# One copy of the hidden row, three taps a gate, and a new layout of the side work in a ConvLSTM row loop

## The chip, the cores and the metric

One Trainium2 chip, all 8 cores, each with its own two images of the batch of 16; nothing is exchanged. The metric is the device time in microseconds of the slowest core, as the median of several executions. Engines: PE is TensorE, ACT is ScalarE, DVE is VectorE, POOL is GpSimd, SP is SyncE, which here only issues DMAs.

## The reference

Four layers on an input of 16 images of 96 x 16 x 16, all in float32:

- a convolutional LSTM that walks down the 16 rows of an image. With x the row, `h = conv(x, w_i2s * mask)` (taps left and centre), `s = conv(hid, w_s2s, 3 taps) + h`, gates `o, f, i, g = sigmoid(s)`, `c = f*c + i*g`, `hid = o*tanh(c)`; hid has 48 channels, each gate too. Then `x = x + conv(hid, w_skip * mask) + b_skip`
- `x = x + R(groupnorm(x))`, with R two orthogonal 16 x 16 maps (products of 16 Householder reflections each) over width and height
- twice: layer norm, 6-head attention over 256 tokens, residual; layer norm, a mixture of 4 experts (2 kept per token), residual.

## The kernel before

The program is written out by hand, one instruction stream per engine, tied by semaphores; each engine runs its stream in order. Lines are those of the kernel before.

**The row loop.** For row r, TensorE does `hidden_gates(r)` (L540): it waits for hid of row r, then does the products of the four gates, in the pairs G, F and I, O, on top of what `input_gates(r)` has put into the same PSUM banks a row earlier. The tile `hid` (L109) holds two copies of the hidden row: partitions 0 to 47, and partitions 64 to 111 one column shifted. So one product with 112 rows of weights does two taps, and two products a gate (L548 and L551) do three. A float32 product stands in the trace as two records. ScalarE then does the sigmoids (L358, L362, L364), VectorE the product with the old cell (L1071) and a scan that adds the two terms (L1074), ScalarE tanh (L366), VectorE hid = o * tanh twice, once per copy (L1086, L1088). These are the semaphores `hid_first` and `hid_done`, and TensorE waits for both.

**Beside the chain.** TensorE puts input gates of the next row, a skip product for finished rows (`skip`, L556, by `SKIP_ROWS`), parts of the next layer (`transpose_image`, `select_rows`, `map_sums`, `mix`) and idle products (`keep_warm`, L512: 128 x 512 on zeros, L515) behind the hidden gates. VectorE calls `beside_gates(r)` (L1021) ahead of row r's L1071: Householder steps by `REFL_PLAN` (`reflect_dot` L969, `reflect_add` L974), additions of skip products to the image (`add_skip` L980), low parts of weights for two-part products (`low_part` L994), the spatial map (L998), sums (L1004, L1007), and the second layer's bias parts (`round_b2` L1012, `split_b2` L1017). ScalarE rounds the weights to their high parts (L352) behind tanh in rows 3 to 13, and copies the selected reflection rows (L374, row 11) and the transposed image (L344).

**Behind the loop** come the last skip additions and statistics for the group norm (L985, L1101 to L1111), its power on GpSimd (L304), the mix, tokens (L659), layer norm statistics (L1129 to L1136), the power (L310), `norm_apply` (L1141), transposes (L665), and attention; the heads of the first image are divided in `normalise_heads` (L1172). `low_part(0, 0, ...)` must be done before the first projection, `low_part(0, 1, ...)` and the bias parts before the first experts.

```python
for q in pair:
    mm(gate_out(r, q), ws[:, 1, q, :], hid[:, r, :, 2:W + 2], ...)
for q in pair:
    last = mm(gate_out(r, q), ws[:, 0, q, :], hid[:, r, :, 0:W], ...)
```

SP issues the loads in this order: LSTM weights in two pieces, constants, attention and expert weights of layer 0 and of layer 1; ScalarE's queue loads the image and the reflection vectors.

## Time and profile before

| | |
|---|---|
| median of 3 executions | 153.85 us (153.37 to 153.88) |
| the profiled execution's own time | 153.77 us |
| its span on the slowest core (3) | 152.0 us; other cores 150.6 to 151.3 us |
| mean granted TensorE clock | core 3 0.996, all others 1.000; in the 40 slices of the span only the last is under 9 tenths |
| busy share | PE 94%, PEld (weight loads) 78%, DVE 61%, ACT 54%, POOL 13% |
| chain that ended last, by engine | PE 73%, DVE 16%, ACT 5%, issue 3% |
| idle products (L515) | 113, 36.5 us of PE |

All rows are of core 3. A timeline gives for each piece its start from the span's start, its length, engine, line, operation, tiles (out<-in), shapes and count; in brackets the idle time of the engine before it and what ended it. Matmuls are pipelined, so that their pieces overlap: the distance from start to start is the time they take of the engine. The row loop runs to about 44 us, the stage up to attention to about 52 us.

### The profile page before, as it was taken

To read this page: it belongs to the slowest core of one execution; us is meant where nothing else is said; L and a number is where in the kernel's file an instruction comes from. 1 tells how busy PE (TensorE), PEld (TensorE's weight loads), DVE (VectorE), ACT (ScalarE), POOL (GpSimd) and SP (SyncE) were. 2 spreads that over 40 slices of the span, in tenths; PEclk is the share of its full clock that TensorE was granted. 3 is DMA by queue.
4 is the path that set the end of the run, shared out by engine and by line. 5 is a ranking of instruction groups with operands and counts; after the bars stand their busy time and mean duration, and the time that the engine had idled before them with its cause. 6 is when DMAs were issued, how large, how long until landed. Compare 5 with 4: busy or idle time off the path is not lost.

```text
span 152.0 us, 3843 instructions; the slowest of 8 cores (150.6 to 152.0 us)
## 1 busy us (share of the span) xinstructions
PE 142.6 (94%) x1509; PEld 117.9 (78%) x1509; DVE 92.9 (61%) x366; ACT 82.3 (54%) x225; POOL 19.9 (13%) x40
## 2 busy tenths in 40 slices
PE   6999899999789799999999999999999899999991
PEld 5667567778466478876789999988677678999990
DVE  3147887877778769743238857796277413853711
ACT  3033556675477375747545545856662754564541
POOL 7612000000001300001040141000000104014000
PEclk9999999999999999999999999999999999999998
DMA  5999950000000000000000000000000000000001
GB/s 142 204 299 306 335 192 0 6 0 4 0 4 2 0 0 0 4 0 4 0 0 0 4 0 2 0 4 2 0 0 4 0 0 0 4 0 0 4 0 52
DMA packets 1377, 6.01 MB, mean 40 GB/s; under 512 B 176, under 2 KB 400, under 8 KB 1104
## 3 DMA queue, kind: packets, MB, share of 16 engines
q1 hardware_dynamic: 1200, 5.54, 12.2%
q10 hardware_dynamic: 160, 0.23, 0.7%
q8 instruction: 12, 0.20, 0.5%
q14 instruction: 5, 0.04, 0.1%
HBM read 5.57 MB, written 0.20 MB: 38 GB/s over the span
## 4 chain that ended last, share of the span: by engine, by line
PE 73%; DVE 16%; ACT 5%; issue 3%; POOL 0%; DVEq 0%
PE psum L832 13%; PE psum L515 13%; PE psum L813 5%; PE psum L767 4%; PE psum L817 4%; PE psum L814 4%; DVE i_cell L1074 2%; PE psum L742 2%; PE psum L676 2%; PE psum L680 2%; PE psum L758 2%; ACT cell_tanh L366 2%; PE psum L706 2%; PE psum L751 2%; DVE i_kept L1071 2%
## 5 line engine op out<-in xcount | busy, mean ns | idle before, releaser
L515 PE MATMUL psum<-idle 128*128 128x512 f32 (+1 forms) x113 | 36.5, 446 | 1.2 <-DVE idle L954 1.2
L448 ACT ACTIVATE act_h<-psum,ffn_w 128x256 f32<-128x256 f32 x48 | 22.5, 473 | 18.1 <-PE psum L817 18.1
L832 PE MATMUL psum<-ffn_w,act_h 128*128 128x96 f32 x192 | 27.9, 271 | 0.0
L832 PEld LDWEIGHTS psum<-ffn_w,act_h 128*128 128x128 f32 x192 | 25.0, 191 | 0.1
L515 PEld LDWEIGHTS psum<-idle 128*128 128x128 f32 x113 | 20.7, 205 | 5.0 <-DVE idle L954 1.2
L813 PE MATMUL psum<-xh,w_high 128*128 128x256 f32 x48 | 17.3, 361 | 0.2
L817 PE MATMUL psum<-xl,w_high 128*128 128x256 f32 x48 | 13.8, 288 | 0.0
L310 POOL TENSOR_TENSOR ln_rstd<-ln_var,half_neg 128x2 f32<-128x2 f32 x8 | 5.6, 698 | 61.1 <-DVE ln_var L1136 61.0
L814 PE MATMUL psum<-xh,w_low 128*128 128x256 f32 x48 | 13.5, 280 | 0.0
L416 ACT ACTIVATE neg_high<-psum,const 112x256 fp32r<-112x256 f32 x24 | 9.8, 472 | 4.9 <-PE psum L680 4.8
L431 ACT ACTIVATE probs_T<-psum 128x384 f32<-128x384 f32 x24 | 10.1, 492 | 3.9 <-PE psum L758 3.9
L1159 DVE TENSOR_REDUCE blk_max<-psum 128x6 f32<-128x768 f32 x12 | 11.3, 953 | 1.2 <-PE psum L715 1.0
L548 PEld LDWEIGHTS psum<-hid,lstm_w 112*48 112x48 f32 x120 | 5.6, 123 | 8.0 <-DVE hid L1086 6.9
L1240 DVE SCALAR_TENSOR_TENSOR tok<-psum,gate,tok 128x96 f32<-128x96 f32 x28 | 7.6, 313 | 5.7 <-PE psum L832 5.4
L1152 DVE TENSOR_TENSOR qk_split<-psum,neg_high 112x512 fp32r<-112x512 f32 x12 | 8.3, 690 | 4.2 <-ACT neg_high L416 4.0
L358 ACT ACTIVATE zero_gf<-psum 112x32 f32<-112x32 f32 x16 | 3.2, 199 | 13.4 <-PE psum L551 9.3
L813 PEld LDWEIGHTS psum<-xh,w_high 128*128 128x128 f32 x48 | 9.2, 191 | 1.5 <-issue 1.4
L817 PEld LDWEIGHTS psum<-xl,w_high 128*128 128x128 f32 x48 | 9.0, 188 | 0.3
L814 PEld LDWEIGHTS psum<-xh,w_low 128*128 128x128 f32 x48 | 9.2, 191 | 0.0
L316 POOL TENSOR_TENSOR g_exp<-euler,g_diff 128x8 f32<-128x8 f32 x4 | 6.5, 1636 | 19.3 <-DVE g_diff L1203 19.3
L548 PE MATMUL psum<-hid,lstm_w 112*48 112x32 f32 x120 | 6.9, 212 | 2.2 <-DVE hid L1088 2.0
L366 ACT ACTIVATE cell_tanh<-i_cell 48x32 f32<-48x32 f32 x16 | 3.6, 227 | 7.5 <-DVE i_cell L1074 7.5
(177 smaller groups left out, 308.6 us busy)
## 6 DMA issues: line engine op xcount, KB each, us to landing
ffn_w<-in_ffn SPq DMA_DIRECT2D x2, 1544.0 KB, 16.4
att_w<-in_att SPq DMA_DIRECT2D x2, 432.0 KB, 11.9
const<-in_const SPq DMA_DIRECT2D x1, 761.5 KB, 8.4
lstm_w<-in_lstm SPq DMA_DIRECT2D x1, 252.4 KB, 6.9
lstm_w<-in_lstm SPq DMA_DIRECT2D x1, 252.0 KB, 3.8
image<-in_x ACTq DMA_DIRECT2D x1, 192.0 KB, 4.0
out<-out_sb SPq DMA_DIRECT2D x2, 96.0 KB, 1.7
vecs<-in_vecs ACTq DMA_DIRECT2D x1, 34.0 KB, 6.7
```

The source lines that it names most:

```text
L416: last = nc.scalar.activation(neg_high[:, b, j % 2, a, :], own_bank(b, QK[j])[0:GM, a * T:(a + 1) * T], ACT.Copy, scale=neg)
L431: nc.scalar.activation(probs_T[:, b, h, :], own_bank(b, SCORES[h // 2][h % 2])[:, 0:3 * HALF], ACT.Exp, scale=QK_SCALE[l]).then_inc(exp_do ...
L448: nc.scalar.activation(act_h[:, b, i % 3, :], own_bank(b, HIDDEN[i % 2])[:, 0:T], ACT.Gelu, bias=part(ffn_w[l], FFN_AT, "b1")[:, i:i + 1]) ...
L515: mm(bank[at][:, 0:n], idle[:, 0:HALF], idle[:, 0:n], start=True, stop=True)
L548: mm(gate_out(r, q), ws[:, 1, q, :], hid[:, r, :, 2:W + 2], start=False, stop=False, skip_group_check=True)
L813: mm(out, w1_high[l][:, w], xh[:, cols], start=True, stop=False)
L814: mm(out, w1_low[l][:, w], xh[:, cols], start=False, stop=False)
L817: mm(out, w1_high[l][:, w], xl[:, cols], start=False, stop=True).then_inc(h_mm[b], 1)
L832: last = mm(out[:, t, :], act_h[:, b, i % 3, t * HALF:(t + 1) * HALF], part(ffn_w[l], FFN_AT, "w2")[:, i * C:(i + 1) * C], start=False, st ...
L1152: tt(qk_split[:, b, j, :, :].rearrange("p a t -> p (a t)"), own_bank(b, QK[j])[0:GM, :], neg_high[:, b, j % 2, :, :].rearrange("p a t -> p ...
L1159: nc.vector.tensor_reduce(blk_max[:, b, 2 * j:2 * j + 2, :], pair, AX.X, ALU.max).then_inc(s_max[b], 1)
L1240: last = stt((last_tok if final else tok)[:, at, :], out[:, t, :], gate_scalar[:, at, e, :], tok[:, at, :], ALU.mult, ALU.add)
```

## The change

Hid is written once (partitions 0 to 47), and each gate gets three products, one a tap. The products still run over 112 rows of weights; rows that no tap uses meet zeros. The middle tap's weights go into a tile of their own, `ws_mid`, by two more DMAs on SP's queue (its rows from 48 up are loaded from a block of the weights that is zero); TensorE waits for them before row 1. In the rows, skip products and their additions are grouped otherwise (`SKIP_ROWS`, `ADD_ROWS`), two reflections stand in each of rows 3 to 10, select, transposes, map sums and mix move to rows 11 to 14, and the number of idle products is in `IDLE_ROWS` (3 in most rows in place of 4). Three low parts and two casts move behind the loop, and `split_b2` moves into the attention of layer 0.

```diff
@@ -39,8 +39,9 @@
 GN_EPS, LN_EPS = 1e-5, 1e-5
 QK_SCALE = (D ** -0.5, C ** -0.5)
 ROWS = 128
-SKIP_ROWS = ((0, 4), (4, 8), (8, 11), (11, 15), (15, 16))
-STAT_ROWS = ((0, 11), (11, 15), (15, 16))
+SKIP_ROWS = ((0, 8), (8, 12), (12, 15), (15, 16))
+ADD_ROWS = (11, 13)
+STAT_ROWS = ((0, 12), (12, 15), (15, 16))
 _LSTM = [("wi", 2 * NGATE * FEAT), ("mi", NGATE * FEAT), ("ws", 2 * NGATE * FEAT), ("wskip", C), ("mskip", C), ("bskip", 1)]
@@ -86,6 +87,7 @@
         lstm_w = sb("lstm_w", [GM, LSTM_N])
+        ws_mid = sb("ws_mid", [GM, NGATE, FEAT])
         const = sb("const", [128, CONST_N])
         att_w = [sb(f"att_w{l}", [ROWS, ATT_N]) for l in range(LAYERS)]
         ffn_w = [sb(f"ffn_w{l}", [128, FFN_N]) for l in range(LAYERS)]
@@ -101,6 +103,7 @@
         tri = part(const, CONST_AT, "tri").rearrange("p (e j) -> p e j", e=NE)
         wi = part(lstm_w, LSTM_AT, "wi", slice(0, C)).rearrange("p (t q m) -> p t q m", t=2, q=NGATE)
         ws = part(lstm_w, LSTM_AT, "ws").rearrange("p (t q m) -> p t q m", t=2, q=NGATE)
+        taps = (ws[:, 0, :, :], ws_mid[:], ws[:, 1, :, :])
         wskip = part(lstm_w, LSTM_AT, "wskip")
         bskip = part(lstm_w, LSTM_AT, "bskip", slice(0, C))
@@ -189,13 +192,13 @@
         gate = sb("gate", [128, TILES, NE])
...
@@ -227,7 +230,8 @@
         MASKED_W = 2
         SETUP_N = 17
         REFL_STEPS = 5 + 2 * H
-        REFL_PLAN = (None, None, None, (0, 3), (3, 6), (6, 8), (8, 10), (10, 12), (12, 14), (14, 16)) + (None,) * 6
+        IDLE_ROWS = (0,) + (3,) * 7 + (2, 3, 3, 1, 1, 2, 2, 3)
+        REFL_PLAN = (None,) * 3 + tuple((j, j + 2) for j in range(0, H, 2)) + (None,) * 5
         GATE_STEPS = 13
         ROUND_ROWS = ((3, 6), (9, 11))
         ATT_CUTS = (0, QKV // 2, QKV)
@@ -262,6 +266,11 @@
         def _(sp):
             sp.dma_start(lstm_w[:, 0:LSTM_FIRST], lstm_d[:, 0:LSTM_FIRST]).then_inc(lstm_first, 16)
             sp.dma_start(lstm_w[:, LSTM_FIRST:], lstm_d[:, LSTM_FIRST:]).then_inc(lstm_loaded, 16)
+            first, end = LSTM_AT["ws"]
+            middle = (first + end) // 2
+
+            for rows, source in ((slice(0, FEAT), lstm_d[G1:GM, first:middle]), (slice(FEAT, GM), lstm_d[FEAT:GM, middle:end])):
+                sp.dma_start(ws_mid[rows, :, :].rearrange("p q m -> p (q m)"), source).then_inc(ws_loaded, 16)
             sp.dma_start(const[:, :], const_d).then_inc(const_loaded, 16)
             for l in range(LAYERS):
                 sp.dma_start(att_w[l][:, :], att_d[l]).then_inc(att_loaded[l], 16)
@@ -373,7 +382,7 @@
                     act.wait_ge(refl_mm, 1)
                     nc.scalar.activation(refl_rows[:].rearrange("p k w -> p (k w)"), bank[REFL_BANK][:, 0:3 * W], ACT.Copy
                                          ).then_inc(refl_copied, 1)
-                if r == 10:
+                if r == 12:
                     copy_image(0)
             load_table(1, ACT.Exp)
             copy_image(1)
@@ -542,21 +551,18 @@
                 for pair in ((G, F), (I, O)):
                     if G in pair:
-                        pe.wait_ge(hid_first, r)
                         pe.wait_ge(hid_done, r)
-                    for q in pair:
-                        mm(gate_out(r, q), ws[:, 1, q, :], hid[:, r, :, 2:W + 2], start=False, stop=False,
-                           skip_group_check=True)
-                    for q in pair:
-                        last = mm(gate_out(r, q), ws[:, 0, q, :], hid[:, r, :, 0:W], start=False, stop=True,
-                                  skip_group_check=True)
-                        if q != G:
-                            last.then_inc((gf_mm, gf_mm, i_mm, o_mm)[q], 1)
+                    for tap in range(3):
+                        for q in pair:
+                            last = mm(gate_out(r, q), taps[tap][:, q, :], hid[:, r, :, tap:tap + W], start=False, stop=tap == 2,
+                                      skip_group_check=True)
+                            if tap == 2 and q != G:
+                                last.then_inc((gf_mm, gf_mm, i_mm, o_mm)[q], 1)
             def skip(g):
                 r0, r1 = SKIP_ROWS[g]
-                pe.wait_ge(hid_first, r1)
+                pe.wait_ge(hid_done, r1)
                 if g >= 2:
                     pe.wait_ge(skip_add, g - 1)
                 mm(bank[SKIP_BANK[g % 2]][0:C, 0:(r1 - r0) * BW].rearrange("c (b h w) -> c h b w", h=r1 - r0, b=B), wskip,
@@ -568,15 +574,15 @@
                               image[:, b, 8 * k:8 * (k + 1), :].rearrange("c h w -> c (h w)"), ident[0:C, 0:C])
 ...
@@ -609,6 +615,7 @@
             keep_warm(7, 3)
             pe.wait_ge(hid_zeroed, HID_ZEROS)
             pe.wait_ge(lstm_loaded, 16)
+            pe.wait_ge(ws_loaded, 16 * 2)
             for r in range(1, H):
                 hidden_gates(r)
                 if r + 1 < H:
@@ -617,29 +624,19 @@
                     if SKIP_ROWS[g][1] == r:
                         pe.wait_ge(masked_w, MASKED_W)
                         skip(g)
-                if r == 9:
-                    pe.wait_ge(skip_add, 2)
+                if r == 11:
+
+                    pe.wait_ge(refl_step, REFL_STEPS)
                     pe.wait_ge(const_loaded, 16)
+                    for k in range(3):
+                        select_rows(k)
+                if r == 12:
+                    pe.wait_ge(skip_add, 1)
                     transpose_image(0)
-                if r == 10:
-
-                    pe.wait_ge(refl_step, REFL_STEPS)
-                    select_rows(0)
-                    select_rows(1)
-                if r == 11:
-                    select_rows(2)
-                if r == 12:
                     map_sums()
-                if r in (12, 13):
-                    mix(0, 1, (r - 12) * HALF, HALF)
-                if r in (14, 15):
-                    mix(0, 0, (r - 14) * HALF, HALF)
-                if r < 10:
-                    keep_warm(7, 4)
-                elif r < 15:
-                    keep_warm(5, 3)
-                else:
-                    keep_warm(gf_bank(14), 3)
+                if r in (13, 14):
+                    mix(0, 14 - r)
+                keep_warm(7 if r < 11 else 5 if r == 11 else 4 if r < 15 else gf_bank(14), IDLE_ROWS[r])
             skip(len(SKIP_ROWS) - 1)
             keep_warm(2, 2)
             pe.wait_ge(skip_add, len(SKIP_ROWS))
@@ -1035,33 +1032,23 @@
                         reflect_add(j)
                     reflect_dot(end - 1)
-                for g in range(len(SKIP_ROWS) - 2):
-                    if SKIP_ROWS[g][1] == r - 1:
-                        add_skip(g)
-                if r == 10:
-                    low_part(0, 0, 0)
-                    dve.wait_ge(setup, SETUP_N)
-                    copy(ones_r[:], ones_r[:].bitcast(F32)).then_inc(b2_done, 1)
-                    dve.wait_ge(const_loaded, 16)
-                    round_b2(0)
+                if r in ADD_ROWS:
+                    add_skip(ADD_ROWS.index(r))
                 if r == 11:
                     low_part(0, 0, 1)
-                    low_part(0, 1, 0)
                 if r == 12:
                     spatial_map(0)
                     spatial_map(1)
                 if r == 13:
-                    low_part(0, 1, 1)
                     separate_sums()
+                if r == 14:
+                    low_part(0, 0, 0)
+                    dve.wait_ge(setup, SETUP_N)
+                    copy(ones_r[:], ones_r[:].bitcast(F32)).then_inc(b2_done, 1)
                 if r == 15:
-                    low_part(0, 1, 2)
-                    split_b2(1)
-                if r == 14:
-                    dve.wait_ge(skip_add, 3)
+                    dve.wait_ge(skip_add, 2)
                     image_stats(0, 0)
                     image_stats(0, 1).then_inc(gn_part, 1)
-                    round_b2(1)
-                    split_b2(0)
             dve.wait_ge(hid_zeroed, HID_ZEROS)
             for r in range(H):
@@ -1083,13 +1070,12 @@
                 dve.wait_ge(tanh_done, r + 1)
                 o = out_gate[G1:GM, :].rearrange("m (b w) -> m b w", b=B)
                 c_tanh = cell_tanh[G1:GM, :].rearrange("m (b w) -> m b w", b=B)
-                tt(hid[0:FEAT, r + 1, :, 1:W + 1], o, c_tanh, ALU.mult).then_inc(hid_first, 1)
-                if r + 1 < H:
-                    tt(hid[G1:GM, r + 1, :, 0:W], o, c_tanh, ALU.mult).then_inc(hid_done, 1)
+                tt(hid[0:FEAT, r + 1, :, 1:W + 1], o, c_tanh, ALU.mult).then_inc(hid_done, 1)
             dve.wait_ge(skip_add, len(SKIP_ROWS) - 1)
             for b in range(B):
                 last = image_stats(1, b)
             last.then_inc(gn_part, 1)
+            low_part(0, 1, 0)
             add_skip(len(SKIP_ROWS) - 1)
             dve.wait_ge(skip_add, len(SKIP_ROWS))
             for b in range(B):
@@ -1100,6 +1086,7 @@
             for b in range(B):
                 last = nc.vector.bn_aggr(gn_mv[:, b, :], gn_stats[:, b, :, :].rearrange("c k s -> c (k s)"))
             last.then_inc(gn_step, 1)
+            low_part(0, 1, 1)
             dve.wait_ge(gn_mm, 1)
             tt(gn_dev[:], gn_mv[:, :, 0], bank[GN_BANK][0:C, 0:B], ALU.subtract)
             ts(gn_neg_mean[:], bank[GN_BANK][0:C, 0:B], -1.0, None, ALU.mult).then_inc(gn_step, 1)
@@ -1107,6 +1094,8 @@
             for b in range(B):
                 last = stt(gn_square[:, b:b + 1], gn_dev[:, b:b + 1], gn_dev[:, b:b + 1], gn_mv[:, b, 1:2], ALU.mult, ALU.add)
             last.then_inc(gn_step, 1)
+            round_b2(0)
+            round_b2(1)
             dve.wait_ge(gn_mm, 2)
             ts(gn_var[:], bank[GN_BANK][0:C, 0:B], GN_EPS, None, ALU.add).then_inc(gn_step, 1)
@@ -1245,6 +1234,7 @@
                 dve.wait_ge(y_added[b], NE * (l + 1))
                 norm_stats(2 * (l + 1), b)
+            low_part(0, 1, 2)
             for b in range(B):
                 dve.wait_ge(mix_tr, b + 1)
                 norm_stats(0, b)
@@ -1272,6 +1262,8 @@
                     reduce_scores(l, 1, 1)
                     reduce_scores(l, 1, 2)
                     make_shift(l, 1)
+                    split_b2(0)
+                    split_b2(1)
                     normalise_heads(l, 0)
                 else:
                     split_tokens(first, 1)
```

## Rows read from the trace of the kernel before

**Rows 1.** Timeline of one row of the loop, all engines: start us, us, engine line operation.
```profile
11.39 0.19 DVE L1088 TENSOR_TENSOR hid<-out_gate,cell_tanh 48x32 f32<-48x32 f32 x1
...
11.72 0.28 PE L548 MATMUL psum<-hid,lstm_w 112*48 112x32 f32 x4
...
11.80 0.29 PE L551 MATMUL psum<-hid,lstm_w 112*48 112x32 f32 x4
...
12.13 0.20 ACT L358 ACTIVATE zero_gf<-psum 112x32 f32<-112x32 f32 x1 [0.99 <-PE psum L551]
...
12.36 0.19 DVE L1071 TENSOR_TENSOR i_kept<-zero_gf,i_cell 48x32 f32<-48x32 f32 x1
...
12.56 1.19 PE L515 MATMUL psum<-idle 128*128 128x512 f32 x4
...
13.23 0.19 DVE L1086 TENSOR_TENSOR hid<-out_gate,cell_tanh 48x32 f32<-48x32 f32 x1 [0.29 <-ACT cell_tanh L366]
13.45 0.19 DVE L1088 TENSOR_TENSOR hid<-out_gate,cell_tanh 48x32 f32<-48x32 f32 x1
```

**Rows 2.** Timeline of VectorE in the loop.
```profile
10.30 0.19 DVE L1071 TENSOR_TENSOR i_kept<-zero_gf,i_cell 48x32 f32<-48x32 f32 x1 [1.22 <-ACT zero_gf L358]
...
20.79 0.16 DVE L969 SCALAR_TENSOR_TENSOR refl_prod<-refl,vecs 32x16 f32<-32x16 f32 x1
...
21.35 0.07 DVE L969 DVE_READ_ACCUMULATOR refl_prod<-refl,vecs 32x1 f32 x1
...
29.23 0.69 DVE L994 TENSOR_TENSOR qkv_low<-att_w,qkv_high 128x512 fp32r<-128x512 f32 x1
29.84 0.22 DVE L1044 CAST ones_r<-ones_r 128x128 fp32r<-128x128 f32 x1
...
32.45 0.19 DVE L1071 TENSOR_TENSOR i_kept<-zero_gf,i_cell 48x32 f32<-48x32 f32 x1
...
34.21 0.76 DVE L998 TENSOR_TENSOR spatial<-refl_rows 128x256 f32<-128x256 f32 x2
35.00 0.19 DVE L1071 TENSOR_TENSOR i_kept<-zero_gf,i_cell 48x32 f32<-48x32 f32 x1
...
42.69 0.19 DVE L1071 TENSOR_TENSOR i_kept<-zero_gf,i_cell 48x32 f32<-48x32 f32 x1
```

**Rows 3.** Timeline of TensorE in the loop, rows 8 to 10.
```profile
25.03 0.28 PE L548 MATMUL psum<-hid,lstm_w 112*48 112x32 f32 x4
...
27.20 0.28 PE L548 MATMUL psum<-hid,lstm_w 112*48 112x32 f32 x4
...
30.19 0.61 PE L585 MATMUL psum<-refl,const 32*128 32x16 f32 x4
```

**Rows 4.** Timeline of VectorE from the loop's last write on; in brackets the idle time before.
```profile
43.67 0.19 DVE L1086 TENSOR_TENSOR hid<-out_gate,cell_tanh 48x32 f32<-48x32 f32 x1
...
44.31 0.25 DVE L980 SCALAR_TENSOR_TENSOR image<-psum,lstm_w,image 96x32 f32<-96x32 f32 x1
...
46.65 0.16 DVE L1111 TENSOR_SCALAR gn_var<-psum 96x2 f32<-96x2 f32 x1 [0.42 <-PE psum L653]
...
67.61 0.23 DVE L1172 RECIPROCAL den<-psum 128x12 f32<-128x12 f32 x1 [1.65 <-PE psum L777]
```

**Rows 5.** Groups of VectorE by form, 9.6 to 44 us: count, busy us, mean ns.
```profile
L1017 DVE SCALAR_TENSOR_TENSOR b_split<-b_high,const,ffn_w 2x384 fp32r<-2x384 f32 x2 | 1.2, 603 | 0.0
...
L1012 DVE CAST b_high<-ffn_w 2x384 fp32r<-2x384 f32 x2 | 0.7, 336 | 0.0
```

**Rows 6.** Timeline of TensorE at the start: idle products, and row 1's first product.
```profile
1.19 5.49 PE L515 MATMUL psum<-idle 128*128 128x256 f32 x13 [1.19 <-DVE idle L954]
...
9.65 0.28 PE L548 MATMUL psum<-hid,lstm_w 112*48 112x32 f32 x4
```

**Rows 7.** Timeline of SP's queue: the issue of the constants.
```profile
1.64 0.42 SPq L265 DMA_DIRECT2D const<-in_const  x1
```

**Rows 8.** The page's DMA issues: count, KB, us from issue to landing.
```profile
const<-in_const SPq DMA_DIRECT2D x1, 761.5 KB, 8.4
```

More of the change, by code:

```diff
@@ L189, in build @@
         gate = sb("gate", [128, TILES, NE])
-        lstm_first, lstm_loaded, x_loaded, const_loaded, vec_loaded = (sem(n) for n in (
-            "lstm_first", "lstm_loaded", "x_loaded", "const_loaded", "vec_loaded"))
+        lstm_first, lstm_loaded, ws_loaded, x_loaded, const_loaded, vec_loaded = (sem(n) for n in (
+            "lstm_first", "lstm_loaded", "ws_loaded", "x_loaded", "const_loaded", "vec_loaded"))
         att_loaded = [sem(f"att_loaded{l}") for l in range(LAYERS)]
@@ L196, in build @@
         hid_zeroed, idle_set, masked_w, setup = (sem(n) for n in ("hid_zeroed", "idle_set", "masked_w", "setup"))
-        gf_mm, i_mm, o_mm, gf_done, i_done, o_done, kept_done, cell_done, tanh_done, hid_first, hid_done = (sem(n) for n in (
-            "gf_mm", "i_mm", "o_mm", "gf_done", "i_done", "o_done", "kept_done", "cell_done", "tanh_done", "hid_first", "hid_done"))
+        gf_mm, i_mm, o_mm, gf_done, i_done, o_done, kept_done, cell_done, tanh_done, hid_done = (sem(n) for n in (
+            "gf_mm", "i_mm", "o_mm", "gf_done", "i_done", "o_done", "kept_done", "cell_done", "tanh_done", "hid_done"))
         skip_mm, skip_add = sem("skip_mm"), sem("skip_add")
@@ L569, in transpose_image, with mix @@
                 last.then_inc(img_tr, 1)
-            def mix(k, b, at=0, n=T):
+            def mix(k, b):
                 pe.wait_ge(img_copied, k + 1)
@@ L577, in mix @@
                     pe.wait_ge(ones_copied, 1)
-                last = mm(bank[MIX_BANK[b]][0:C, at:at + n], image_T[:, k, b, :], spatial[:, k, at:at + n],
-                          start=k == 0 and at == 0, stop=k == TB - 1, skip_group_check=True)
+                last = mm(bank[MIX_BANK[b]][0:C, 0:T], image_T[:, k, b, :], spatial[:, k, :],
+                          start=k == 0, stop=k == TB - 1, skip_group_check=True)
                 if k == TB - 1:
```

## The prediction

> **What bounds the kernel now.** I read the page's busy times first: TensorE is busy in 94% of the span, which proves little, since idle products fill its gaps. The chain of waits says more: in the first 44 us it runs row by row through TensorE, ScalarE and VectorE, so I went through the timeline of that stretch, one engine after the other. One row is a loop of dependent steps [rows 1]. From the first hidden product (11.72) to ScalarE's gate (12.13) it is 0.41; to the product with the old cell (12.36) 0.23; to the first write of hid (13.23) 0.87 through scan and tanh; to the second write (13.45) 0.22; and the next product starts 0.33 after a second write starts, as 11.39 to 11.72 shows. The sum is 2.06 to 2.07, the shortest row there is. TensorE's own work in it is 0.84 of products and 1.19 for four idle ones, 2.03: it is just covered.
>
> VectorE has a window in each row, from the end of the second write to the next product with the cell: 2.06 - 0.87 - 0.22 - 0.22 = 0.76. Side work that fits costs nothing; what doesn't makes the row longer. Two reflections fit: in one such row dots begin at 20.79 and end by 21.42 [rows 2]. Three don't, nor two with a skip addition, nor the long weight parts. So the 14 steps from row 1's product with the cell (10.30) to row 15's (42.69) take 32.39 [rows 2], not 14 x 2.065 = 28.91: 3.5 us is side work that overflows.
>
> **The change, row by row.** Hid is written once: -0.22. The third tap adds two products ahead of the gate: two products (four records) take 0.08 to 0.09, from 11.72 to 11.80 [rows 1]: +0.09. A covered row is then 2.065 - 0.22 + 0.09 = 1.935. The window becomes 1.935 - 0.87 - 0.22 = 0.85, wider. The input product (I) waits for four more records, 0.09, of which ScalarE's order takes nothing: its result is needed 0.5 after the gate starts. Three taps for I and O put 0.18 on TensorE, which has 0.84 + 0.18 + 3/4 x 1.19 = 1.91 of work: covered, by a hair.
>
> Rows 2 to 7 then carry nothing or two reflections: 1.935 each. Row 8 the same, but its TensorE work has the skip product of 256 columns and two idle products. The old row with 128 columns and four took 2.17, from 25.03 to 27.20, TensorE-bound [rows 3]; with +0.18 for taps, +0.11 for 128 columns more (two records at the upper clock level, 2.4 GHz) and two idle products less (0.43 to 0.60) it is 1.86 to 2.03. I take 2.0 for the step to row 9: the shorter saving, as the idle ones' 1.19 includes the last one's drain. Rows 10 and 11: 1.94. Row 11's window holds the 256-column skip addition and a 256-column weight part, 0.76 for two such operations [rows 2]. The three row selections now stand together in row 11 on TensorE; two took up to 0.61 [rows 3], three some 0.85, with one idle product: about 2.25 of work.
>
> **Row 12 gains nothing.** The map's two products wait for ScalarE's copy of the rows, which stands behind a weight rounding behind tanh; that order is unchanged, and so is the distance from row 11's cell product (32.45) over the map (34.21) to row 12's (35.00): 2.55 [rows 2]. The wider window and TensorE's 2.25 lie inside it. On TensorE row 12 gets the transposes of the image too, and ScalarE their copy behind a rounding: about 0.63 + 0.33, which ends just when the gate of row 13 is due, so I price it at nothing, at most 0.1. Row 13: a 128-column addition, the sums' copy and product, about 1.0 against 0.85: 2.10. Row 14: 0.61 for a 512-column part (29.23 to 29.84) [rows 2] and the cast's 0.22 fit: 1.95. Row 15: two statistics, 0.6: 1.94. The 14 steps: 7 x 1.935 + 2.0 + 1.94 + 1.94 + 2.55 + 2.10 + 1.95 + 1.94 = 27.97, against 32.39. That is -4.4, and +0.1 since row 1 gets its third tap too: **-4.3**.
>
> **What is given back behind the loop.** There VectorE is itself the chain. (a) The 256-column part ahead of the last skip addition: that began at 44.31, 0.64 after hid's last write (43.67), right behind TensorE's product [rows 4]. The part ends later than that product: +0.2, between 0 and 0.42. (b) The next part stands in a wait for the group product, like the 0.42 before gn_var [rows 4]: nothing, at most 0.1. (c) Two casts of 2 x 384 at 0.34 each [rows 5] in the wait of 0.42: +0.2, between 0.1 and 0.26. (d) The 512-column part ahead of the token statistics, where VectorE comes straight from the mix and waits for next to nothing in the chain: +0.6, between 0.5 and 0.69. It delays both images' statistics, the GpSimd powers and TensorE's transposes behind them. Together **+1.0**. (e) The two splits, 0.60 each [rows 5], go into the wait of 1.65 before the first heads' reciprocal [rows 4]: nothing; without that cover 1.2.
>
> VectorE's operations overlap: the one at 29.23 lasts 0.69, the next starts 0.61 after it [rows 2], and I have taken 0.61. The Trainium skill (VectorE: DVE Perf Modes, The DRAIN you can't avoid) says that the next one doesn't start until the pipe is empty; by that the give-back would be 0.42 + 0.26 + 0.69, some 1.4, and the kernel 150.9. The row speaks against it.
>
> **The new loads.** Two DMAs of 37 and 49 KB go ahead of the constants on SP's queue, in 768-byte pieces, and TensorE waits for both before row 1; the whole loop is queued behind that wait. Row 1 started at 9.65, behind idle products [rows 6]. The constants, next in the same queue, were issued at 1.64 [rows 7] and landed 8.4 later, at 10.04 [rows 8]; that bounds the new ones from above: 10.04 + 0.3 for their bytes gives row 1 0.7 us late. From below nothing. I take nothing, as they are a ninth of the constants' size. All later loads are issued 0.9 us later; the constants are used in row 11, the rest in row 3 or later.
>
> **Sum.** -4.3 + 1.0 = -3.3. The profiled execution took 153.77 (span 152.0), 0.08 below the median of 153.85: 150.5.
>
> **Rivals.** (A) The forecast, 149.8 to 151.2: 0.60. (B) TensorE becomes the bound of every plain row: 0.18 more product time with 0.03 of room; should it need the old 2.07 a row, 11 rows lose 0.13 each, 1.4: 151.9. For it: 2.03 of 2.06 was full before; against it: idle products end with a drain which the next product overlaps. 0.15. (C) The weights land late: +0.7, 151.2. For it: the queue is full by then; against it: size and place. 0.10. (D) Operations don't overlap as in rule or row, 150.9: 0.08. (E) Less is given back, since the parts find gaps: 149.6: 0.03. (F) Slower than before: fewer idle products, and the tail up to the first transposes 1 us longer with the same number of them, let TensorE's clock fall to 1.2 GHz. At the start it was there: 13 idle products in 5.49, 0.42 each, where four took 1.19 [rows 1, 6], a factor of 1.4. It costs 0.4 us for each us of TensorE-bound work, so from 8 us of it on the change is lost; with 10 us it is 154.5. Against it: in the attention behind it TensorE is dense, and no fall of the granted clock is on record in the old loop, whose longer rows leave TensorE idle too. 0.04.
>
> **Numbers.** 0.5%, about what a measurement can tell, is 0.77 us. Slower is F; within 0.5% are B and C with every upper bound, 0.03; faster 0.93. The range leaves out F and the far ends: 149.5 to 152.0.
>
> **What would show it.** Right: plain rows of 1.93 to 1.95 between cell products, about 2.55 from row 11 to 12, the last hid near 39.4 instead of 43.67, and some 1.0 more from there to the first transposed tokens. Wrong: rows of 2.05 with TensorE never waiting (B); a DMA releasing row 1 (C); a row 12 that is shorter; a heads' reciprocal that no longer waits; a granted clock below 0.99.

## The result and the profile after

After: 165.18 us, the median of 4 runs (163.48 to 166.92). Before, beside it: 153.87 (153.37 to 154.04, 4 runs). The ratio is 1.064, 95% interval [1.060, 1.069]: 6.4% slower (7.3% by the medians), where 150.5 was forecast. The effect looks much like a disturbance from outside (a few cores at a lower clock), and the ratios leave out runs that look so; medians and ranges here are over all runs. The kernel before ran 60 times beside the experiments, at 153.39 to 154.36, never with a core below 0.995 of full clock; so the lower clock belongs to the changed kernels.

The spans of the cores come first (the profiled run, 163.48 us):

```profile
core 2: 160.6 us, clock 0.915
core 3: 148.6 us, clock 0.998
core 4: 149.8 us, clock 0.998
core 5: 161.7 us, clock 0.916
```

Two cores take 11 to 12 us more than the rest, at a lower granted clock. The other six end at 148.6 to 149.9, where those of before ended at 150.6 to 152.0. In the other runs it is core 0 alone, or cores 3, 5, 6, or 2, 3, 6, 7. So the change does two things: cores that keep their clock end earlier, and some cores lose it. The page of core 5 shows where (40 slices of 4.04 us; then the idle products):

```profile
PE   7998869999999977999999999999999999999992
PEclk9999996555555999999999999999999999999999
DMA  5999920000000000000000000000000000000001
PE 87%; DVE 5%; issue 3%; ACT 2%; POOL 1%; DVEq 0%; POOLq 0%
L524 PE MATMUL psum<-idle 128*128 128x512 f32 (+1 forms) x97 | 36.7, 497 | 1.2 <-DVE idle L951 1.2
```

From slice 7 to 13 TensorE has half its clock. The chain is TensorE's for 87% instead of 73%. The idle products are fewer (97 instead of 113) and take as long in sum as before. TensorE's timeline on core 5, rows 6 to 9:

```profile
22.57 0.26 PE L541 MATMUL psum<-image,lstm_w 96*48 96x32 f32 x4
22.66 0.25 PE L543 MATMUL psum<-image,lstm_w 96*48 96x30 f32 x2
24.24 0.27 PE L543 MATMUL psum<-image,lstm_w 96*48 96x30 f32 x2 [1.32 <-issue]
24.44 0.96 PE L524 MATMUL psum<-idle 128*128 128x512 f32 x3
...
28.78 0.38 PE L557 MATMUL psum<-hid,lstm_w 112*48 112x32 f32 x4
...
30.52 1.65 PE L524 MATMUL psum<-idle 128*128 128x512 f32 x3
32.10 0.38 PE L557 MATMUL psum<-hid,lstm_w 112*48 112x32 f32 x4
```

and the granted clock there (per stretch of 1 us; the number behind the engines' busy shares):

```profile
24.00:25.00 1.00, 0.76 (x4) 0.65 (x5) 0.26 (x3) 0.06 (x1) 0.00 (x0) 1.00 0.00 0
25.00:26.00 1.00, 1.00 (x26) 0.67 (x24) 0.00 (x0) 0.16 (x1) 0.00 (x0) 0.84 0.06 16
26.00:27.00 1.00, 1.00 (x25) 0.94 (x22) 0.64 (x3) 0.59 (x4) 0.00 (x0) 0.50 0.00 0
...
52.00:53.00 1.00, 1.00 (x5) 0.81 (x5) 0.87 (x5) 0.85 (x3) 0.00 (x0) 0.51 0.00 0
```

TensorE stops for 1.32 us in the middle of a set of four records, with nothing to wait for ("issue"). 1.4 us after it goes on, its clock falls from 2.4 to 1.2 GHz and stays there until 53.0, 27.3 us. Rows then take 3.32 (28.78 to 32.10) instead of 1.92: three idle products take 1.65 instead of 0.96. Every core has such a stop, most have two, always at the same instructions: the last input products of row 4 (0.15 to 0.97 us) and row 7 (0.51 to 1.61). Before has none.

Not every long stop brings the clock down. Of the three longest in row 7, those of core 2 (1.61) and core 5 did; core 4 kept 2.4 GHz behind this one:

```profile
23.69 0.27 PE L543 MATMUL psum<-image,lstm_w 96*48 96x30 f32 x2 [1.33 <-issue]
```

Core 3 had a short stop in each of these rows and no fall. VectorE there answers to [rows 2, 4]:

```profile
11.30 0.19 DVE L1058 TENSOR_TENSOR i_kept<-zero_gf,i_cell 48x32 f32<-48x32 f32 x1
...
13.62 0.19 DVE L1058 TENSOR_TENSOR i_kept<-zero_gf,i_cell 48x32 f32<-48x32 f32 x1
...
30.17 0.19 DVE L1058 TENSOR_TENSOR i_kept<-zero_gf,i_cell 48x32 f32<-48x32 f32 x1
...
32.72 0.19 DVE L1058 TENSOR_TENSOR i_kept<-zero_gf,i_cell 48x32 f32<-48x32 f32 x1
...
39.71 0.19 DVE L1073 TENSOR_TENSOR hid<-out_gate,cell_tanh 48x32 f32<-48x32 f32 x1
...
40.49 0.24 DVE L977 SCALAR_TENSOR_TENSOR image<-psum,lstm_w,image 96x32 f32<-96x32 f32 x1
...
42.86 0.14 DVE L1100 TENSOR_SCALAR gn_var<-psum 96x2 f32<-96x2 f32 x1
...
44.69 0.68 DVE L991 TENSOR_TENSOR w_low<-ffn_w,w_high 128x512 fp32r<-128x512 f32 x1
45.29 0.42 DVE L1118 BATCH_NORM_STATS2 ln_st<-psum 128x6 f32<-128x96 f32 x2
```

The last hid is at 39.71 instead of 43.67. The 14 steps between cell products (9.39 to 38.76) take 29.37; the forecast had 27.97. They are 1.91, **2.32**, 1.92, **2.16**, 1.92, 1.91, **2.69**, 2.09, 1.92, 1.94, 2.55, 2.03, 1.95, 2.06. The second is a matter of its own, on all eight cores (here core 0):

```profile
11.40 0.61 POOL L308 TENSOR_TENSOR refl_vecs<-vecs,refl_coef 32x256 f32<-32x256 f32 x1
11.41 0.74 DVE L1061 TENSOR_TENSOR_SCAN i_cell<-zero_gf,i_kept 48x64 f32<-48x64 f32 x1
```

A scan takes 0.28 elsewhere. Beside GpSimd's 0.61 it takes 0.74, and the row is 0.4 longer.

### The profile page after: what moved, and what is told of

Its sections match the earlier page's. It is cut to its first block, busy times and chain, and to the rows that moved or that the text cites. A ratio compares the mean times of both kernels' runs of the same rounds, so it can differ in the third digit from the quotient of the medians.

```text
span 161.7 us, 4007 instructions; the slowest of 8 cores (148.6 to 161.7 us)
## 1 busy us (share of the span) xinstructions
PE 151.9 (94%) x1607; PEld 126.0 (78%) x1607; DVE 90.3 (56%) x350; ACT 83.1 (51%) x225; POOL 19.9 (12%) x40
## 4 chain that ended last, share of the span: by engine, by line
PE 87%; DVE 5%; issue 3%; ACT 2%; POOL 1%; DVEq 0%; POOLq 0%
PE psum L524 17%; PE psum L829 12%; PE psum L557 8%; PE psum L810 5%; PE psum L764 4%; PE psum L814 4%; PE psum L811 3%; PE psum L543 3%; PE psum L541 2%; PE psum L739 2%; PE psum L673 2%; PE psum L677 2%; PE psum L755 2%; PE psum L703 2%; PE psum L748 2%
## 5 line engine op out<-in xcount | busy, mean ns | idle before, releaser
L524 PEld LDWEIGHTS psum<-idle 128*128 128x128 f32 x97 | 20.0, 228 | 5.4 <-DVE idle L951 1.2
L557 PEld LDWEIGHTS psum<-hid,lstm_w 112*48 112x48 f32 x240 | 11.8, 156 | 7.5 <-issue 5.2
L557 PE MATMUL psum<-hid,lstm_w 112*48 112x32 f32 x240 | 14.3, 241 | 0.3 <-DVE hid L1073 0.3
L1058 DVE TENSOR_TENSOR i_kept<-zero_gf,i_cell 48x32 f32<-48x32 f32 x16 | 3.0, 188 | 15.8 <-ACT zero_gf L367 15.6
L543 PE MATMUL psum<-image,lstm_w 96*48 96x30 f32 x128 | 9.1, 233 | 2.3 <-issue 2.3
L543 PEld LDWEIGHTS psum<-image,lstm_w 96*48 96x48 f32 x128 | 7.4, 156 | 2.5 <-issue 2.5
## 6 DMA issues: line engine op xcount, KB each, us to landing
att_w<-in_att SPq DMA_DIRECT2D x2, 432.0 KB, 11.9
```

The source lines that it names most:

```text
L524: mm(bank[at][:, 0:n], idle[:, 0:HALF], idle[:, 0:n], start=True, stop=True)
L543: last = mm(gate_out(r, q)[:, :, 1:W], wi[:, 0, q, :], x[:, :, 0:W - 1], start=False, stop=False, skip_group_check=True)
L557: last = mm(gate_out(r, q), taps[tap][:, q, :], hid[:, r, :, tap:tap + W], start=False, stop=tap == 2, skip_group_check=True)
```

## The experiments

All times in us. "Fell": runs in which some core had a mean granted clock under 0.98. Shorter falls are not counted there; one of 3.4 us leaves the mean at 0.989.

| kernel | median (range), runs | ratio to before | fell |
|---|---|---|---|
| after | 165.18 (163.48 to 166.92), 4 | 1.064 | 4 of 4 |
| e1_gated | 151.14 (150.28 to 155.88), 4 | 0.981 [0.976, 0.986] | 1 of 4 |
| e2_idle4 | 154.28 (153.62 to 161.54), 10 | 1.004 [1.001, 1.007] | 1 of 10 |
| e3_taps | 153.40 (153.06 to 154.37), 10 | 0.999 [0.997, 1.001] | 0 of 10 |
| e5_side | 165.07 (164.22 to 166.93), 4 | 1.069 [1.066, 1.072] | 4 of 4 |
| e7_gated_pool | 150.15 (149.95 to 159.43), 4 | 0.977 [0.975, 0.978] | 1 of 4 |
| e8_gated_two | 153.63 (150.04 to 155.62), 6 | 0.978 [0.976, 0.980] | 4 of 6 |
| e6_mended | 167.33 (152.04 to 169.67), 12 | 0.996 [0.993, 0.998] | 8 of 12 |
| e9_before_gated | 154.45 (153.75 to 160.44), 6 | 1.003 [1.001, 1.005] | 2 of 6 |
| **e10_round12** | **150.13** (150.00 to 150.32), 4 | **0.976** [0.975, 0.978] | 0 of 4 |
| e11_round12_two | 150.02 (149.17 to 159.40), 6 | 0.974 [0.971, 0.977] | 2 of 6 |
| e12_code | 174.18 (156.11 to 174.76), 4 | none | 3 of 4 |
| e13_pause1 | 153.95 (153.62 to 154.28), 10 | 1.001 [0.999, 1.002] | 0 of 10 |
| e14_pause2 | 160.41 (159.73 to 170.65), 6 | none | 6 of 6 |
| e15_before_idle | 163.21 (154.73 to 164.67), 4 | none | 4 of 4 |
| e16_idle_pause2 | 162.54 (160.53 to 164.74), 4 | 1.044 [1.042, 1.047] | 4 of 4 |

Where a kernel falls, its median says more than its ratio.

**Are the stops late code, and do they cost the clock?**

```diff
 for l in range(LAYERS):
+    if l:
+        sp.wait_ge(ffn_loaded[l - 1], 16)
     sp.dma_start(att_w[l][:, :], att_d[l])...
+    sp.wait_ge(att_loaded[l], 16)
     sp.dma_start(ffn_w[l][:, :], ffn_d[l])...
```

> The changed kernel, but SP issues each of the four large loads only when the one before has landed, so that little stands in the DMA queues. Theory (code): TensorE's two stops in rows 4 and 7 (0.15 to 0.97 and 0.51 to 1.61 us, in the middle of a row of input products, on issue) are waits for its own code, a 16 KB packet queued behind the weight loads; they open the gap after which the clock falls. Then both stops shrink below 0.3 us on every core, no core shows a clock below 0.99, and the time is 148 to 151 us. Rival (idle products): the clock falls because a row has three in place of four; then it still falls on some core and the time stays at 160 to 167 us, whatever the stops do.

With one big load in flight at a time no core of the profiled run stops in mid-row, and 14 us are back: 151.14. The DMA view shows why. Code comes as packets of 16 KB on queues of its own; on core 5 of the changed kernel, from 21 to 22 us:

```profile
q1 hardware_dynamic: 25, 0.16, 38.2%
q8 instruction: 1, 0.02, 5.7%
q14 instruction: 1, 0.01, 2.5%
```

The packet of queue 8 started at 21.9, and TensorE went on at 24.24; the one before started at 14.5, and it went on at 16.94. (The smaller one of queue 14 has none like it near the stop in row 4.) On all eight cores a stop ends 2.2 to 2.4 us after such a packet starts, and 3.2 after it on core 2, where the packet took 1.76 instead of some 0.9. On each core that shows both stops (0, 1, 4, 5, 6), exactly 256 TensorE instructions, 128 weight loads and 128 products, start between the ends of the two. In e1_gated the same packets start 1.8 to 5.0 us earlier, core by core; on core 0 at 10.8 and 17.4 instead of 14.0 and 20.8. The Trainium skill (Runtime: NRT & Kernel Launch, Instruction fetch mechanics) has the code refilled in 16 KiB blocks of 256 instructions. The packets and the distance of the stops agree. The Trainium skill's section also calls the fetch mostly hidden; in this kernel it wasn't, as the 1.32 us show.

One core of the profiled run of e1_gated had a short fall all the same:

```profile
33.75 0.28 PE L560 MATMUL psum<-hid,lstm_w 112*48 112x32 f32 x4 [0.85 <-DVE hid L1076]
```

There the last load was late, ScalarE's weight rounding waited for it ahead of row 12's gates (step 3.45 instead of 2.55), and the clock was down from 34.9 to 38.3. The run of 155.88 has no trace.

**Which part of the change?** Three kernels: after with four idle products a row again (e2); before with one hid write, three taps and three idle products in rows 1 to 9 (e3); after with two writes and two products a gate, so the new layout and idle numbers alone (e5).

```diff
-IDLE_ROWS = (0,) + (3,) * 7 + (2, 3, 3, 1, 1, 2, 2, 3)
+IDLE_ROWS = (0,) + (4,) * 7 + (3, 4, 4, 2, 2, 3, 3, 3)
```

> The changed kernel with one idle product more in rows 1 to 14. Theory (code): the stops stay, since the rows' code is no shorter; rows 1 to 10 become TensorE-bound at 2.13 in place of 1.92, and the clock still falls on some core, 160 us or more. Rival (idle products): no core falls, and the time is 151 to 153 us.

> The kernel before with hid written once and three taps alone, three idle products in rows 1 to 9, side work where it was. By the terms of the prediction plain rows take 1.92, the others 0.22 less, together about 2.5 us less. Theory (code): a row has 86 instructions in place of 72 on TensorE, so stops of 0.2 us or more appear in rows 4 to 8, and the clock may fall on some core (then 160 us). If the side work's layout alone is behind the fall: 151 to 152 us and a clock of 1.0.

> The changed kernel with two writes of hid and two products a gate as before: the layout of the side work and of the idle products alone. A plain row is 2.06. Overflow that goes: 2.2 us; given back behind the loop: 1.0; together 152 to 153 us. Theory (code): rows have 70 instructions and take 2.06, so the stops are under 0.3 us and the clock stays at 1.0. Rival (idle products): the clock falls as in the changed kernel, 160 us or more.

e2: rows are TensorE-bound at 2.14, stops of up to 1.05 remain on seven cores, and yet only one run of ten falls: 154.28. That is neither the 160 of the theory nor the 151 to 153 of the rival: one idle product more a row mostly holds the clock, and costs the gain. e3 has stops up to 1.04 and no core under 0.98 (the lowest mean is 0.984), but also no gain (0.999): its row 3 takes 2.67, row 8 up to 3.14. e5, of which the theory expected no fall, falls like the change. In its profiled run core 0 fell at a stop of 2.01, three others stopped for about 1.0 and kept their clock, and core 4 fell at 32.7, where the rows have one or two idle products, with no wait above 0.27 anywhere in its loop. Cores 3, 4 and 7 also fell for 3.4 us between 51 and 57 us, behind the loop. So hid and taps need not be there for a fall; the new layout with its idle numbers does it. Whether e3 was spared by its idle numbers or by its stops being shorter than the change's 1.61 isn't shown.

**The old kernel with the parts alone.** e9 is before with the gated loads, e12 before with its four idle products of 512 columns cut into twelve of 170 (88 TensorE instructions a row instead of 72, weight loads and products together; the change has 86).

```diff
-keep_warm(7, 4)
+keep_warm(7, 12, 170)
```

> The kernel before with the gated loads alone. It has no stops in rows 4 and 7 and a clock of 1.0, so the gating should bring it nothing: theory 153.6 to 154.0, within 0.2% of before, with at most a longer row 11 or 12 on a few cores where ScalarE waits for the last load (then up to 1 us more, 154.5). Rival: the loads at full rate slow the old loop too (through the queues or the instruction fetch), and it gains 0.5 us or more; then part of the gated version's gain over the change is not the clock.

> The kernel before, with the four idle products of 512 columns in rows 1 to 9 cut into twelve of 170: the same columns, but TensorE has 88 instructions a row instead of 72, as many as in the changed kernel (86). Theory: more code per us is what makes the fetch of TensorE's instructions late while the weights load; TensorE then stops mid-row for 0.3 us or more on some cores in rows 3 to 7, which the kernel before never does, and the time grows by 0.3 to 1.5 us, more where a core's clock falls. Rival: the stops come from where the loads stand in the queues (they are issued 0.9 us later in the change), not from the amount of code: no stop, 153.5 to 154.2 as before.

e9 missed: gating brings the old kernel nothing (153.75 to 154.55 in the runs without a fall), but on one core the code came late even so (packet at 18.2, on the others 12.5 to 16.6), and it fell too:

```profile
20.45 0.19 PE L535 MATMUL psum<-image,lstm_w 96*48 96x32 f32 x1 [1.72 <-issue]
...
21.00:22.00 1.00, 1.00 (x3) 0.80 (x4) 0.00 (x0) 0.00 (x0) 0.00 (x0) 0.57 0.14 14
```

e12: stops of 0.23 to 0.51 in row 4 on four cores of the profiled run, as theory had it, and in three of four runs one or two cores at 0.86 to 0.87 and 174 us. That more instructions a row bring such stops into the old kernel is shown. That the stops also brought those three runs down is not, as the profiled run kept its clock and the cut idle products are themselves another load on TensorE. That more code is needed is refuted: e15 below has fewer instructions a row and stops too.

**A stop by hand, and the idle numbers, in the old kernel.** e13 and e14 make TensorE wait ahead of row 10 for one or two tiny loads, when weights and fetches are over. e15 takes the change's idle numbers alone, e16 both.

```diff
+for n in range(PAUSES):
+    sp.wait_ge(cell_done, 10)
+    sp.dma_start(pause_to[:, :], vecs_d[0:1, 0:16]).then_inc(paused, 16)
+    sp.wait_ge(paused, 16 * (n + 1))
...
+if r == 10:
+    pe.wait_ge(paused, 16 * PAUSES)
```

> The kernel before, with one stop made by hand: TensorE waits ahead of row 10's hidden products, at some 26 us, for a tiny load that SP issues after row 9's cell product. It stops TensorE about 1 to 1.5 us longer than otherwise; loads and code are done with by then. Theory (a stop of TensorE alone brings the clock down, whatever the layout and the idle products): granted clock 0.5 on several cores from about a us after the stop, rows of 3.4 us for 10 us or longer, 158 or more. Rival 1: a stop of this length costs its own length, 1.0 to 1.5 us, and no clock: 154.8 to 155.4; then it takes a longer stop or fewer idle products as well.

> The kernel before with the stop by hand made of two tiny loads, one after the other (one stopped TensorE for only 0.36 to 0.47 us and cost nothing). The stop ahead of row 10's hidden products should now be 1.7 to 2.1 us, as long as the longest that the changed layout had. Theory (a stop of this length alone brings the clock down, also in the old layout with its four idle products): the granted clock goes to 0.5 on most cores within a us of it and stays there for 4 to 25 us; 157 to 165. Rival: it costs its length only, 155.2 to 156, clock 0.98 or more: then few idle products or a place in the row are needed too.

> The kernel before with the changed kernel's number of idle products alone (3 in rows 1 to 7, 2, 3, 3, 1, 1, 2, 2, 3 behind), nothing else changed. Theory: with fewer instructions a row and no new code there is no stop, and fewer idle products alone bring no clock down: 153.3 to 153.9, clocks of 0.995 or more. Rival: the lower number of idle products alone lets the clock fall, as the layout experiment suggested on the core that fell without a stop: 157 or more in part of the runs.

> Both: the kernel before with the fewer idle products and the stop of two tiny loads ahead of row 10. Theory (the stop starts the fall, the number of idle products decides how long it lasts): more cores fall than with four idle products and the stop, and they stay at 0.5 longer, since rows 11 to 14 are full at the lower clock even with one or two idle products; 158 to 166. Rival (either is harmless, or the idle products play no part): the same time as with the stop and the old number.

e13's stop was too short to tell (0.32 to 0.47). Two loads gave 1.46 to 1.63 in the profiled run, on cores 3 and 7 of e14:

```profile
29.95 0.28 PE L557 MATMUL psum<-hid,lstm_w 112*48 112x32 f32 x4 [1.62 <-DMA pause_to<-in_vecs]
...
32.00:33.00 1.00, 1.00 (x16) 0.52 (x14) 0.68 (x2) 0.33 (x1) 0.00 (x0) 0.50 0.00 0
```

```profile
30.71 0.28 PE L557 MATMUL psum<-hid,lstm_w 112*48 112x32 f32 x4 [1.63 <-DMA pause_to<-in_vecs]
...
32.00:33.00 1.00, 1.00 (x7) 0.57 (x6) 0.71 (x3) 0.95 (x3) 0.00 (x0) 1.00 0.00 0
```

Core 3 fell for 17 us, core 7 not at all, from the same stop: it is a matter of chance at this length (26 of 48 cores over the six runs). With the fewer idle products (e16; stops of 1.77 to 2.11, as the row before is idle longer) all eight fall in every run, in the profiled one for 17 to 20 us. Since these stops are longer too, e16 doesn't tell apart the length of the stop and the number of idle products. And e15, which was expected harmless, falls without a stop by hand: core 3

```profile
35.30 0.30 PE L548 MATMUL psum<-hid,lstm_w 112*48 112x32 f32 x4 [0.64 <-DVE hid L1088]
...
35.00:36.00 1.00, 0.70 (x21) 0.73 (x22) 0.94 (x4) 0.57 (x2) 0.00 (x0) 0.71 0.00 0
36.00:37.00 1.00, 1.00 (x21) 0.94 (x18) 0.63 (x3) 0.59 (x3) 0.00 (x0) 0.50 0.00 0
```

ahead of row 13, behind two rows with one idle product each. Cores 6 and 7 fell for 3.4 us in the wait of 1.05 ahead of the last row. The other cores had the same waits and kept their clock; cores 2 and 4, whose code came late and stopped them for 0.62 and 1.00 in row 5, are among these. The rival is right here: fewer idle products alone can bring the clock down. The theory "it takes a stop" falls. Either can do it and neither always does. What made the long falls in e15's other runs (162.35 to 164.67), which have no trace, isn't known.

**Mends.** e7 is e1_gated with GpSimd's operation held back until row 3's cell is done; e8 is e1_gated with two idle products in rows 1 to 10; e6 has two loads in flight, GpSimd's wait, and 2, 3, 3, 3 idle products in rows 11 to 14.

```diff
 pool.wait_ge(refl_start, 1)
+pool.wait_ge(cell_done, 3)
```

> This is the gated version (each large weight load is issued when the one before has landed, no stops of TensorE in rows 4 and 7) with one wait more: GpSimd starts the reflection vectors after row 3's cell, so that none of its operations of 0.6 us lies on VectorE's scan of row 3. Theory: the step from row 2's to row 3's cell product (2.30 to 2.32 on seven of eight cores) falls to 1.92, the scan there takes 0.28 instead of 0.75, and no other scan grows as long as GpSimd's operations start behind it; the time falls by up to 0.4 us, to about 150.7. Rival 1: the long step comes from something that only coincides with GpSimd's work, and stays at 2.3. Rival 2: the GpSimd operations, now a row later, fall on another scan, and the same 0.4 is lost one or two rows later; time unchanged at 151.1.

> The gated version with two idle products instead of three in rows 1 to 10 (rows 11 to 15 unchanged). It leaves TensorE idle for some 0.3 us more in each row, spread evenly, with no stop. Theory (it takes a stop as well as few idle products to bring the clock down): steps stay at 1.91 to 1.92 in rows 1 to 8, granted clocks stay at 0.99 or more but for the cores with a long row 12, time 150.8 to 152. Rival (the share of idle time alone brings it down): the granted clock falls to 0.5 on several cores within rows 2 to 8 with no stop ahead of it, steps go to 2.8 or more there, time 158 or more.

> The changed kernel with three mends: of the large loads at most two are in flight (att 0 and ffn 0 at once, att 1 when att 0 has landed, ffn 1 when ffn 0 has), GpSimd's vectors wait for row 3's cell, and rows 11 to 14 have 2, 3, 3, 3 idle products instead of 1, 1, 2, 2. Theory: two in flight bring the last load earlier than one does, so that ScalarE's rounding in row 11 waits no more and row 12 is 2.55 on every core; the instruction packets pass between the loads, stops are below 0.3 us; granted clock 0.99 or more on all cores; time 149.9 to 150.5, which is what was forecast for the change itself. Rival 1: with 1.5 MB ahead of them the instruction packets come late, TensorE stops 0.5 us or more in row 4 or 7 again and some core falls to 0.5: 155 or more in part of the runs. Rival 2: the added idle products delay rows 11 to 14 by 0.2 each: 151 to 151.5.

In e7 the scan is back at 0.28 and the operation meets the next write of hid instead (core 0):

```profile
11.70 0.61 POOL L312 TENSOR_TENSOR refl_vecs<-vecs,refl_coef 32x256 f32<-32x256 f32 x1 [0.57 <-DVE i_cell L1065]
11.81 0.55 DVE L1077 TENSOR_TENSOR hid<-out_gate,cell_tanh 48x32 f32<-48x32 f32 x1 [0.29 <-ACT cell_tanh L379]
```

0.55 instead of 0.19: the step is 2.21 on all eight cores, where the theory had 1.92 and the second rival, which was right in kind, 2.3. In e8, with no such wait but other timing, GpSimd's operation starts 0.1 after VectorE's scan (core 0: 11.30 and 11.20), the scan keeps its 0.28, and the step is 1.85 on all eight cores. So the cause is the overlap, when VectorE's operation starts while GpSimd's runs, and it holds for the scan and for the write of hid. The Trainium skill (SBUF — State Buffer, SBUF: two separate sides) has a GpSimd operation and a VectorE one with two SBUF inputs lock each other out. Both that grew have two. The scan began 0.01 after GpSimd and took 0.46 more, the write 0.11 after and 0.36 more, less than a full wait of 0.60 and 0.50; GpSimd's times are rough in this profile.

e8's rows were expected at 1.91 and took 1.85: TensorE with three idle products had bound them. Four of its six runs fell and took 153.0 to 155.6 instead of 150.0 and 150.5. In the profiled run row 12 takes up to 4.28 for the late load, and no core fell there, with waits of up to 1.04. e6 missed widely: with 2 MB in flight TensorE stops in row 4 for 0.26 to 1.53 us on seven cores, and the core with the 1.53 is down for 41 us. e7's run of 159.43, with five cores under 0.99, has no trace.

**The version that keeps the gain.**

```diff
-ROUND_ROWS = ((3, 6), (9, 11))
+ROUND_ROWS = ((3, 6), (9, 12))
```

> The gated version with GpSimd's wait, and ScalarE rounds the second layer's feed-forward weights in rows 12 to 14 instead of 11 to 13, so that it doesn't wait for the last gated load ahead of row 12's gates. Theory: the long row 12 (2.8 to 4.3 us on one to three cores of a run) was that wait; with it gone row 12 is 2.55 on every core, TensorE stops nowhere, no core's granted clock falls, and every run lies at 149.8 to 150.4. That is the change's own gain without its stops. Rival: the last load lands later than 33 us on some core, or the clock falls for want of idle products in rows 12 to 15 anyway: some runs at 152 or more.

> The same with two idle products instead of three in rows 1 to 10. Theory: rows 1 to 7 and 9 take 1.85 instead of 1.92 (with three idle products TensorE was what bound them), 0.5 us less in all: 149.3 to 149.9, the clock stays at 1.0. Rival: TensorE, idle a fifth of the time, falls to 1.2 GHz in part of the runs: 153 or more. If every run is as fast as this, the number of idle products by itself did not cost the changed kernel its clock.

e10, that is e7 with the last rounding a row later, has no mid-row stop in its profiled run, no core below 0.995 in any, and all four runs within 0.32 us: 150.13, 2.4% faster than before. e11, with two idle products in rows 1 to 10, gains up to 0.9 more and falls in two of six runs (159.4, 159.2), which have no trace. Four runs are few: that e10 never falls, and that the third idle product is what keeps it up, isn't shown.

## Why the prediction was wrong

**The step that failed is (F), the clock**, which stood at a chance of 0.04 and at nothing in the sum. Three things in it were wrong.

- Its chance. The argument against it was that before's longer rows leave TensorE idle too without a fall. But before's waits are 0.42 at most inside the loop, and 0.82 once, ahead of the last row. With the new idle numbers the same kernel (e15) has 0.65 ahead of rows 4 and 13 and 1.05 ahead of the last, and falls. And the change added stops of up to 1.61, of which the prediction had none.
- Its length. 8 to 10 us of TensorE-bound work were assumed. The clock was down for 27.3 us, as every row is TensorE-bound at the lower level (3.32 and more), to the end of the loop. That is some 16 us of work at the upper level, by the next point.
- Its price. 0.4 us for each us of work was assumed, from a factor of 1.4. Core 5 ended 11.9 behind core 4 (161.7 against 149.8), which had the same stop in row 7 and no fall; 0.8 of it is core 5's longer stop in row 4. So the fall cost about 11 us in 27.3, which is 0.7 for each us of work, the same as 3.32 for a row of 1.92. The factor was misread from the rows: the 0.30 for one of four holds the end of the last product, and two of the 13 that gave 0.42 have half the columns. One more idle product adds 0.23 at the upper level (1.19 for four, 0.96 for three) and 0.43 at the lower (1.65 for three, 0.79 for one).

So (F)'s 154.5 was far short of 165.2, and idle products were priced in the sum only by what they take from the row, not by what they hold up.

**What no step had**: TensorE's own code arrives by DMA, beside the weights, and its lateness stops the engine. The stops themselves cost core 3 about 1.0 (0.23 in row 4, 0.75 in row 7), and a core that fell behind one lost 11 more. The part on the new loads asked only when the weights land, and there it was right: `ws_mid` landed 4.0 to 5.8 us after its issue, and TensorE didn't wait for it (C false).

**The row.** 1.935 was forecast, 1.91 to 1.92 measured. The parts differ: the gate comes 0.51 behind the first product instead of 0.41, the +0.09 of the third tap; but the product starts 0.24 behind the write instead of 0.33, so the dependent chain is 1.85 (seen in e8 and e11), and what binds is TensorE, whose work I had at 1.91. So 1.935 came out by luck: I took the chain as the bound and had it 0.085 too long, and TensorE's work happened to lie near. The mechanism of rival (B), TensorE as the bound of every plain row, was true, at 1.91 and not at its 2.07: it cost 0.06 over the chain.

**The loop.** -4.3 was forecast. Of the 1.40 by which core 3 missed 27.97, 0.98 are the stops and 0.385 the scan beside GpSimd, an overlap that before missed by timing: there GpSimd's operation started 0.10 after the scan (12.75 and 12.65), which took 0.28. Row 12 was right to the hundredth (2.55), row 13 was 2.03 (2.10), row 9's step 2.09 (2.0), row 15's 2.06 (1.94). Without stops (e7, core 0: 9.03 to 37.25) the loop takes 28.22. That row 12 cannot gain was true only of the order as it was: with the rounding out of the way (e10) it takes 2.20, and rows 13 to 15 give 0.32 of these 0.35 back.

**The give-back** was 0.58 instead of 1.0, as in rival (E), which stood at 0.03: from the last hid to the first transposed tokens 8.01 (39.71 to 47.72), before 7.43. (a) 0.14 instead of 0.2 (0.78 to the skip addition, before 0.64 [rows 4]); (b) 0, right; (c) 0.03 instead of 0.2, the casts fit in the wait; (d) 0.42 instead of 0.6, since before VectorE had waited there for the tokens' product; (e) nothing, right: the reciprocal still waits 0.60. Operations overlap as [rows 2] had it: 44.69 to 45.29 is 0.60 for one of 0.68, so (D) is false. The Trainium skill's section that the prediction cites for the other way (VectorE: DVE Perf Modes, The DRAIN you can't avoid) goes on to say that an operation that isn't held starts earlier, and these 0.60 agree with that.

**Together** the fastest core ends at 148.6 (core 3), which with the 1.8 around the span is 150.4; the slowest of those that kept their clock ends at 149.9, which is 151.7. Without stops (e7 and e10) it is 150.1. That this is so near the forecast is in part luck: plain rows of 1.91 and a smaller give-back make up for GpSimd's overlap and rows 9 and 15. The forecast still failed, since the metric is the slowest of eight cores and each of them can fall.

**Open**: why of two cores with the same stop one falls and the other doesn't; why the clock came back after 3.4 us in e1_gated, 13.7 in e9 and only at the end of the loop or behind it in others; what exactly holds a code packet up, as it was late on one core and early on another with the same loads.

## What to carry to other kernels

Idle products that hold TensorE's clock are not slack: before removing one, ask how long the longest gap becomes, and price a fall by the whole stretch that is TensorE-bound at half clock, on the slowest of all cores. A kernel written out at length streams its own code; keep few bytes of loads in flight while a chain of short instructions runs (in e9 one load in flight still left a stop of 1.72 on one core), look for "issue" in the middle of a group, and for the instruction queue in the DMA view. An operation of GpSimd and one of VectorE that did not meet may meet when the timing shifts.

## What the runs showed that was not expected

- Code packets of 16 KB came 1.8 to 5.0 us later beside four queued weight loads than beside one, and TensorE stopped 0.15 to 2.01 us for them, always at the same instructions of a kernel, in the change 256 apart.
- A stop of 1.46 to 1.63 us with four idle products a row brought TensorE from 2.4 to 1.2 GHz on 26 of 48 cores; 1.77 to 2.11 with fewer idle products on 32 of 32. Some cores also fell with waits of only 0.64 and 0.85, and one with none above 0.27, where one or two idle products stand in a row.
- The clock stayed down for 3.4 to 41 us, on core 5 of the change for 27.3 us in which TensorE was never idle.
- VectorE's scan took 0.74 instead of 0.28, and a product of two tiles 0.55 instead of 0.19, beside a GpSimd product of 0.61. A scan that had started 0.1 before GpSimd kept its 0.28.
